# Routing between attention and experts: expert chosen from the logits, picks and residual additions rearranged over the engines

## What was changed

- The expert is chosen by comparing the logits less their maximum with zero, in one operation with the multiplication by the expert's number; the exponentials go to a tile of their own and give the gate's weight only (`weigh`), later.
- The 0/1 picks compare against the slot number without the overflow term. VectorE makes those of batch 0 in one operation in place of GpSimd's four, and those of batch 1 tile by tile; `pick_first` waits tile by tile.
- The output products of tiles 4 to 7 are issued and signalled tile by tile. For tiles 6 and 7 TensorE adds the residual into PSUM with an identity matmul; VectorE takes the statistics and normalises from PSUM, and ScalarE copies the sum to SBUF. Tiles 4 and 5 are still added on VectorE.
- The counting of batch 0 moves ahead of the last output products, and its slots are computed before batch 1's residuals.
- One `gelu` on a 128x4 tile ahead of the first expert.
- Batch 1's transposed rows use banks 0 and 7.

```diff
-        X1_BANKS = ((4, 5), (1, 6))
+        X1_BANK = {TB: 4, TB + 1: 5, TB + 2: 1, TB + 3: 6}
+        H2_BANKS = ((0, 1), (0, 7))
...
-                sp.wait_ge(x1_done, TB // 2 * (b + 1))
+                sp.wait_ge(x1_done, 2 + b)
+                if b:
+                    sp.wait_ge(x1_by_act, 1)
...
-            pool.wait_ge(slot_kept, 1)
-            for t in range(TB):
-                nc.gpsimd.tensor_scalar(picks[:, t], slot_no[:], g_one[:, 7, t:t + 1], None,
-                                        ALU.is_equal).then_inc(picks_by_pool, 1)
-                pool.wait_ge(picks_by_pool, t + 1)
-
...
-                e_b = gate_e[:, b * TB:(b + 1) * TB]
-                nc.scalar.activation(e_b, e_b, ACT.Exp).then_inc(gate_exp, 1)
+                ts = slice(b * TB, (b + 1) * TB)
...
 
             gate_exps(0)
...
+            for t in (TB + 2, TB + 3):
+                last = nc.scalar.copy(xres[:, t, :], bank[X1_BANK[t]][:, 0:D])
+            last.then_inc(x1_by_act, 1)
             act.wait_ge(cols_saved, 1)
...
-            nc.scalar.activation(h2T[:, 1, 0, :], bank[0][:], ACT.Identity, bias=h2_cols[:, 0, 1, 0:1],
+            nc.scalar.activation(h2T[:, 1, 0, :], bank[H2_BANKS[1][0]][:], ACT.Identity, bias=h2_cols[:, 0, 1, 0:1],
                                  scale=h2_cols[:, 1, 1, 0:1]).then_inc(h2T_by_act, 1)
...
             act.wait_ge(first_done, 1)
...
-            def residual(k, from_banks):
+            def residual(k, from_bank):
 
                 dve.wait_ge(wo_done, k + 1)
...
                     dve.wait_ge(xg_done, NT)
...
-                for i, from_bank in enumerate(from_banks):
-                    ts = slice(2 * k + i, 2 * k + i + n)
-                    y = bank[from_bank][:, 0:n * D].rearrange("p (t d) -> p t d", t=n)
-                    last = nc.vector.tensor_tensor(xres[:, ts, :], xres[:, ts, :], y, ALU.add)
-                last.then_inc(x1_done, 1)
+                ts = slice(2 * k, 2 * k + 2)
+                nc.vector.tensor_tensor(xres[:, ts, :], xres[:, ts, :],
+                                        bank[from_bank][:].rearrange("p (t d) -> p t d", t=2), ALU.add).then_inc(x1_done, 1)
                 dve.wait_ge(x1_done, k + 1)
+
+            def residual_of_tile(t):
+
...
+            def choose(b):
+                gates, tops, _, top, _, best, _, number, _, _ = of_batch(b)
+                ts = slice(b * TB, (b + 1) * TB)
...
                 dve.wait_ge(logits_done, b + 1)
                 link(nc.vector.tensor_reduce(top, logits, AX_X, ALU.max))
                 nc.vector.tensor_tensor(gates, logits, over_e(top), ALU.subtract).then_inc(gate_sub, 1)
-
-            def choose(b):
-                gates, tops, top, total, best, place, number, over, gate = of_batch(b)
+                dve.wait_ge(gate_sub, b + 1)
+                nc.vector.scalar_tensor_tensor(out=tops, in0=gates, scalar=0.0, in1=expert_no[:, ts],
+                                               op0=ALU.is_equal, op1=ALU.mult).then_inc(expert_marked, 1)
+                dve.wait_ge(expert_marked, b + 1)
+                link(nc.vector.tensor_reduce(best, tops, AX_X, ALU.max))
+                nc.vector.tensor_tensor(onehot[:, ts], tops, over_e(best), ALU.is_equal).then_inc(onehot_done, 1)
+                link(nc.vector.tensor_scalar(number, best, -float(CAP), float(E * CAP), ALU.mult, ALU.add))
+
+            def weigh(b):
+                _, _, exps, top, total, _, _, _, _, gate = of_batch(b)
...
                 dve.wait_ge(gate_exp, b + 1)
-                nc.vector.tensor_reduce(total, gates, AX_X, ALU.add).then_inc(exps_taken, 1)
-                nc.vector.tensor_reduce(top, gates, AX_X, ALU.max).then_inc(exps_taken, 1)
+                nc.vector.tensor_reduce(total, exps, AX_X, ALU.add).then_inc(exps_taken, 1)
+                nc.vector.tensor_reduce(top, exps, AX_X, ALU.max).then_inc(exps_taken, 1)
...
                 link(nc.vector.reciprocal(total, total))
-                link(nc.vector.tensor_tensor(gate, top, total, ALU.mult))
-                link(nc.vector.tensor_tensor(gates, gates, over_e(total), ALU.mult))
-                link(nc.vector.tensor_tensor(tops, gates, over_e(gate), ALU.is_equal))
-                link(nc.vector.tensor_tensor(tops, tops, expert_no[:, b * TB:(b + 1) * TB], ALU.mult))
-                link(nc.vector.tensor_reduce(best, tops, AX_X, ALU.max))
-                nc.vector.tensor_tensor(onehot[:, b * TB:(b + 1) * TB], tops, over_e(best),
-                                        ALU.is_equal).then_inc(onehot_done, 1)
-
-                link(nc.vector.tensor_scalar(number, best, -float(CAP), float(E * CAP), ALU.mult, ALU.add))
                 dve.wait_ge(tags_done, 1)
-                nc.vector.tensor_copy(h2x[:, b * TB:(b + 1) * TB, D + 1 + b], gate).then_inc(gate_tagged, 1)
-
...
+                nc.vector.tensor_tensor(h2x[:, b * TB:(b + 1) * TB, D + 1 + b], top, total,
+                                        ALU.mult).then_inc(gate_tagged, 1)
+
+            def number_tokens(b):
+
...
                 link(nc.vector.tensor_tensor(tops, counts, onehot[:, ts], ALU.mult))
                 link(nc.vector.tensor_reduce(place, tops, AX_X, ALU.add))
-                nc.vector.tensor_scalar(over, place, float(CAP), float(FAR), ALU.is_ge,
-                                        ALU.mult).then_inc(place_taken, 1)
                 nc.vector.tensor_tensor(number, place, number, ALU.add).then_inc(place_taken, 1)
...
+
+            def bound_tokens(b):
+
+                _, _, _, _, _, _, place, number, over, _ = of_batch(b)
+                link(nc.vector.tensor_scalar(over, place, float(CAP), float(FAR), ALU.is_ge, ALU.mult))
                 dve.wait_ge(gate_tagged, b + 1)
-                nc.vector.tensor_tensor(slot_i[:, ts], number, over, ALU.add).then_inc(slots_done, 1)
-                nc.vector.tensor_tensor(g_one[:, 7, ts], number, over, ALU.add).then_inc(slot_kept, 1)
+                nc.vector.tensor_tensor(slot_i[:, b * TB:(b + 1) * TB], number, over, ALU.add).then_inc(slots_done, 1)
+
+            def pick(lo, hi):
+                number = g_one[:, 4, lo:hi]
+                nc.vector.tensor_tensor(picks[:, lo:hi], number.unsqueeze(2).to_broadcast([P, hi - lo, CAP]),
+                                        slot_no[:].unsqueeze(1).to_broadcast([P, hi - lo, CAP]),
+                                        ALU.is_equal).then_inc(picks_by_dve, 1)
...
+            def x1_rows(t):
+                return bank[X1_BANK[t]][:, 0:D] if t >= TB + 2 else xres[:, t, :]
+
             def norm_pair(k):
...
-                row_stats(range(2 * k, 2 * k + 2))
+                for t in range(2 * k, 2 * k + 2):
+                    if t >= TB + 2:
+                        dve.wait_ge(wo_done, 2 + t - TB + 1)
+                    nc.vector.bn_stats(stats[:, t, :], x1_rows(t)).then_inc(stats_done, 1)
...
-                    nc.vector.tensor_scalar(h2[:, t, :], xres[:, t, :], meanvar[:, t, 0:1], rstd[:, t:t + 1],
+                    nc.vector.tensor_scalar(h2[:, t, :], x1_rows(t), meanvar[:, t, 0:1], rstd[:, t:t + 1],
...
-                nc.vector.tensor_scalar(h2T[:, b, c, :], bank[c][:], h2_cols[:, 1, b, c:c + 1],
+                nc.vector.tensor_scalar(h2T[:, b, c, :], bank[H2_BANKS[b][c]][:], h2_cols[:, 1, b, c:c + 1],
...
-            start_gates(0)
+            choose(0)
             norm(NG // 2 - 1, last_bank)
-            choose(0)
...
-            residual(2, X1_BANKS[0])
+            weigh(0)
+            number_tokens(0)
+            bound_tokens(0)
+
+            residual_of_tile(TB)
+            residual_of_tile(TB + 1).then_inc(x1_done, 1)
+            dve.wait_ge(x1_done, 3)
             norm_pair(2)
-            residual(3, X1_BANKS[1])
             norm_pair(3)
             normalise_pair(2)
-            place_tokens(0)
             normalise_pair(3)
             modulate_columns(1, 1)
-            start_gates(1)
+            dve.wait_ge(masks_done, 3)
+            pick(0, TB)
             choose(1)
-            place_tokens(1)
-
-            dve.wait_ge(slot_kept, 2)
-            nc.vector.tensor_tensor(picks[:, TB:], g_one[:, 7, TB:].unsqueeze(2).to_broadcast([P, TB, CAP]),
-                                    slot_no[:].unsqueeze(1).to_broadcast([P, TB, CAP]),
-                                    ALU.is_equal).then_inc(picks_by_dve, 1)
+            weigh(1)
+            number_tokens(1)
+            pick(TB, TB + 1)
+            bound_tokens(1)
+            for t in range(TB + 1, NT):
+                pick(t, t + 1)
+
             dve.wait_ge(first_done, 1)
...
-            def wo_half(k, banks, c):
-
-                b = 2 * k // TB
-                for t in range(2):
-                    q = (2 * k + t) % TB
-                    last = nc.tensor.matmul(bank[banks[t]][:, 0:D], attnT[DC * b + c][:, q * P:(q + 1) * P],
-                                            wo_ga[:, b, c, :], start=(c == 0), stop=(c == DC - 1))
-                return last
```

(103 more changed lines are left out.)

## What the kernel has to compute

```python
h = layernorm(x) * (1 + ca) + sa
x = x + ga * attention(h)
h = layernorm(x) * (1 + cb) + sb
gates = softmax(h @ w_gate);  idx1 = argmax(gates);  mask1 = one_hot(idx1, E)
locations1 = cumsum(mask1, axis=0) - mask1
mask1 = mask1 * (locations1 < capacity)
# token s goes to row locations1[s] of its expert, weighted by gates[s, idx1[s]]
h = gelu(einsum('ecd,edf->ecf', dispatched, w1))
x = x + gb * combined(einsum('ecf,efd->ecd', h, w2))
```

## Where the time went without the edit

| | before |
|---|---|
| median of 3 runs | 310.39 us (309.79 to 310.66) |
| the profiled execution: its own time / its span | 309.86 us / 308.1 us |
| TensorE busy (matmul) | 291.3 us, 95% |
| VectorE busy | 219.6 us, 71% |
| ScalarE busy | 166.8 us, 54% |
| GpSimd busy | 99.6 us, 32% |
| granted TensorE clock, mean | 0.995 of full speed |

### Profiler output for the unedited kernel

How to read it: one execution, slowest core, us unless ns; L and a number is a source line. 1 busy time by engine, 2 the same in 40 slices (tenths; PEclk the granted TensorE clock), 3 DMA queues, 4 the chain that set the end, 5 groups by cost and what they waited for, 6 DMA issues and landing times.

```text
span 308.1 us, 4760 instructions
## 1 busy us (share of the span) xinstructions
PE 291.3 (95%) x1735; PEld 152.4 (49%) x1735; DVE 219.6 (71%) x361; ACT 166.8 (54%) x327; POOL 99.6 (32%) x118
## 2 busy tenths in 40 slices
PE   7999999999999999999999999999979999999990
PEld 3544233333333343333343333354446789999980
DVE  7688889999989999899899999726785132322321
ACT  1134257787777887788877788776503212111200
POOL 6229600757348996000000000001017722222331
PEclk9999999999999999999999999999999999999998
DMA  7833630266994425825524530445123286011100
GB/s 207 311 81 109 196 82 27 71 153 256 308 258 157 153 72 199 269 61 182 164 71 146 189 120 24 136 176 181 58 68 104 88 244 222 27 33 34 34 31 29
DMA packets 25776, 41.05 MB, mean 133 GB/s; under 512 B 3669, under 2 KB 17269, under 8 KB 25626
## 3 DMA queue, kind: packets, MB, share of 16 engines
q1 hardware_dynamic: 23194, 32.75, 33.0%
q0 software_dynamic: 2560, 8.01, 8.4%
HBM read 29.85 MB, written 10.26 MB: 130 GB/s over the span
## 4 chain that ended last, share of the span: by engine, by line
PE 82%; DVE 9%; issue 2%; ACT 2%; DMA 2%; POOL 1%; SPq 0%; DVEq 0%; POOLq 0%; ACTq 0%
PE bank L1217 19%; PE bank L1245 18%; PE max_pair L1204 10%; PE max_pair L1490 9%; PE bank L1505 9%; DVE sb_negmax L838 4%; PE bank L1103 2%; PE max_pair L1072 2%; DMA sb_experts<-wmod_in 2%; PE bank L1447 1%; PE max_pair L1266 1%; PE bank L1126 1%; ACT sb_probs L709 1%; PE max_pair L1252 1%; DVE sb_stats L780 1%
## 5 line engine op out<-in xcount | busy, mean ns | idle before, releaser
L838 DVE TENSOR_REDUCE sb_negmax<-max_pair 128x2 f32<-128x1024 f32 x128 | 151.1, 1220 | 13.5 <-PE max_pair L1204 13.3
L709 ACT ACTIVATE sb_probs<-bank 128x512 f32<-128x512 f32 x250 | 130.2, 604 | 25.8 <-PE bank L1217 25.8
L1217 PE MATMUL bank<-sb_qx,sb_kx 64*128 64x512 f32 x250 | 85.2, 464 | 1.0 <-ACT sb_probs L709 0.9
L1245 PE MATMUL bank<-sb_probs,sb_vx 128*18 128x512 f32 x512 | 67.4, 598 | 0.7 <-ACT sb_probs L709 0.3
L1217 PEld LDWEIGHTS bank<-sb_qx,sb_kx 64*128 64x128 f32 x250 | 34.7, 184 | 63.8 <-ACT sb_probs L709 56.0
L1204 PE MATMUL max_pair<-sb_kx,sb_qx 62*128 62x512 f32 x256 | 57.2, 432 | 0.9 <-DVE sb_negmax L838 0.7
L564 POOL TENSOR_TENSOR sb_rstd<-sb_rstd,sb_minus_half 128x2 f32<-128x2 f32 x4 | 2.8, 712 | 106.2 <-DVE sb_rstd L979 106.2
L1204 PEld LDWEIGHTS max_pair<-sb_kx,sb_qx 62*128 62x128 f32 x256 | 24.9, 185 | 16.9 <-issue 6.8
L746 ACT ACTIVATE sb_late<-max_pair 128x512 f32<-128x512 f32 x16 | 9.6, 597 | 41.4 <-PE max_pair L1490 41.4
L1490 PE MATMUL max_pair<-sb_attn,sb_experts 128*128 128x128 f32 x256 | 29.8, 275 | 0.6 <-DVE sb_attn L1026 0.6
L1490 PEld LDWEIGHTS max_pair<-sb_attn,sb_experts 128*128 128x128 f32 x256 | 29.5, 192 | 1.0 <-issue 0.7
(11 more groups left out here) (186 smaller groups left out, 259.8 us busy)
## 6 DMA issues: line engine op xcount, KB each, us to landing
sb_experts<-w_in SPq DMA_DIRECT2D x16, 1024.0 KB, 5.1
sb_qx<-qx_scratch SPq DMA_DIRECT2D x30, 128.0 KB, 2.4
qx_scratch<-sb_experts POOLq DMA_DIRECT2D x2, 1024.0 KB, 4.9
sb_kx<-kx_scratch SPq DMA_DIRECT2D x30, 64.0 KB, 2.0
qx_scratch<-sb_experts POOLq DMA_DIRECT2D x3, 512.0 KB, 4.3
routed_scratch<-sb_experts POOLq DMA_DIRECT2D x1, 1040.0 KB, 6.5
sb_probs<-routed_scratch SPq DMA_DIRECT2D x8, 130.0 KB, 2.2
sb_x<-x_in SPq DMA_DIRECT2D x2, 512.0 KB, 4.6
```

The source lines that it names most:

```text
L709: nc.scalar.activation(probs[:, j % 2, i, :], tile_bank[n][:], ACT.Exp, scale=SCALE).then_inc(tile_taken, 1)
L838: nc.vector.tensor_reduce(negmax[:, g % 2, :, i, j], max_pair[n % 2][:], AX_X, ALU.max, negate=True).then_inc(slot_taken, 1)
L1217: nc.tensor.matmul(tile_bank[n][:], kx[rows_h, g % SLOTS, j * P:(j + 1) * P].bitcast(F32R), qx[rows_h, g % SLOTS, i // HALVES, :].bitcast( ...
L1245: last = nc.tensor.matmul(o_bank[32 * i:32 * i + WIDE, :], vx[:, at:at + WIDE], probs[:, j % 2, i, :], start=(j == 0 and g % 2 == 0), stop ...
```

## Forecast, written ahead of the run

One chain of mutual waits among TensorE, VectorE, ScalarE and GpSimd, including TensorE's padding, was taken to bound the stretch from attention to first expert. Gains of 0.85 us (0.1 us earlier normalisation included) and 0.3 us gave 1.2 us less: 309.2 us, range 308.6 to 310.1.

## Timing with the edit

The kernel now needs 0.53% less time.

The changed kernel takes 308.84 us (median of 4, 308.69 to 309.35), the kernel before, run beside it, 310.52 us (median of 4): a ratio of 0.9947, 95% interval 0.9925 to 0.9969. In a second comparison (9 and 28 executions) it was 309.0 against 310.7 us, ratio 0.9961 (0.9942 to 0.9980). By the ratios it is faster by about 0.4 to 0.5%, 1.2 to 1.7 us; the medians are 1.7 us apart in both comparisons.

The account below looks back on a forecast made before the run.

Parts of the forecast that it names:

- The sum: From the end of the attention to the first expert: 0.85 us and 0.3 us won at two meetings, 1.2 us less.
- the second pair of padding matmuls: First meeting, at batch 1's output products: variances ready at 228.6 us, before TensorE asks; padding starts at 229.1, 0.85 us sooner.
- the second meeting: Products of batch 1's picks: TensorE's 1.8 us of padding covers the one-hot and picks, 0.3 us more won.
- the table load was off the path: ScalarE's table load ahead of the first expert: loading it earlier was to change nothing, being off the path.
- the routed rows still land before TensorE needs them: GpSimd's scatters: without 2.74 us of picks the last comes about 2 us sooner, so TensorE need not wait for rows.
- the earlier last normalisation: Ahead of batch 1's output products: six short operations replace the reciprocal's wait, so the last normalisation starts 0.1 us sooner.
- The other side: At batch 1's variances: PSUM statistics and longer products end later, 0.9 us of passes uncovered, about 311.4 us; slower given 0.09.

## Looking back

### Why the prediction was right

The forecast was 309.2 us, 1.2 us below the 310.39 us known then; measured were 308.84 against 310.52 us, and 309.0 against 310.7 us in a longer comparison. Two traces of the changed kernel show 1.10 and 1.20 us in the stage that the change touches, counted from the last value matmuls of the attention (the landmark) to the steady run of the experts. The mechanism was the one forecast. The sum had luck in it: 1.34 us were won up to the first expert, and 0.24 us of them were lost again in a wait that the forecast had excluded. The medians lie 1.7 us apart; the other 0.5 us appear in no trace, and whether they are noise stays open.

**The main cause is that TensorE no longer waits 1.27 us for the variances of batch 1.** The forecast let the second pair of padding matmuls (those whose results nobody reads) start 0.85 us sooner, since TensorE's 12 passes (output products and the added identity matmuls) and the first pair would now cover VectorE's work; it starts 0.80 us sooner, and the transpositions behind it 0.91 us. These 0.91 us add up: from the first padding instruction to the transpositions TensorE takes 3.43 us in place of 5.06, the count of batch 0 (0.11 us) has moved away, and the four added passes cost 0.83 us. With the residual part alone put back, the wait returned (1.47 us), the transpositions came 0.88 us later, the steady run of the experts 0.87 us, and the kernel took 310.17 us, where the changed kernel took 309.0 and the kernel before 310.7 us beside it. Of these 0.88 us, 0.56 us belong to the two additions that TensorE makes into PSUM, 0.32 us to the signal after each tile's product: with the additions alone put back the wait was 1.13 us and the kernel took 309.96 us.

**At the second meeting, the gate of batch 1, 0.37 us were won; 0.3 were forecast,** since TensorE was to wait neither for the one-hot nor for the picks. Ahead of the count of batch 1 TensorE's lead over the kernel before is 0.87 us, at the count 1.07 and at the last picks' matmuls 1.24. With batch 1's choice alone put back to the exponentials, the count started 0.21 us later and the kernel took 309.57 us. At the first expert the lead is 1.34 us; the last 0.1 us is that the picks' matmuls take 1.95 us in place of 2.05.

**GpSimd's part and the table load brought nothing by themselves.** With GpSimd's four comparisons and the late table load put back together, the first expert started at the same 21.42 us after the landmark, the rows of expert 1 within 0.08 us of the changed kernel, and the kernel took 309.70 us. That the table load was off the path was forecast. The forecast also let the last scatter gain from the picks that GpSimd loses (2.74 us); with them back it came only 0.11 us later.

**The step that failed: "the routed rows still land before TensorE needs them", with the last scatter about 2 us sooner.** The scatter came 0.82 us sooner by the clock, 1.32 us against the landmark. The forecast left out two pieces. The slots are computed later against the count than before (1.43 us after its first matmul in place of 1.15), since the picks of the first tile stand ahead of them on VectorE. And GpSimd starts its first scatter 0.83 us after the slots are done, where it used to be amid a series with 0.30 us between scatters. There was also no slack to begin with: in the kernel before, TensorE's weight load already waited 0.40 us for the rows of expert 1, and its matmul began with that load. The rows had to come as much sooner as TensorE did, and came 1.10 us sooner where TensorE was 1.34 us ahead. TensorE now waits for them, 0.24 us in the profile, so this way sets the 1.10 us that the stage gains. With the slots computed ahead of the picks TensorE's wait was gone and the steady run began 0.16 to 0.26 us sooner, though the first expert began 0.16 us later; the kernel's time, 309.16 us, is too coarse to show it.

**A small term that did not arrive:** the earlier last normalisation, 0.1 us in the sum. Its 0.10 us reach ScalarE's copy (4.18 us after the landmark, before 4.28), but the products behind it start at 4.91 us in both. What holds them, the product issued just ahead or the added wait, was not tried. In its place the second padding pair, without a stop ahead of it, takes 0.11 us less (1.71 in place of 1.82).

**The other side** (statistics from PSUM and longer tile products end later than the additions did, 311.4 us) did not come: the last variances end at 229.27 us and the second padding pair, which waits for them, starts at 229.67 us without a stop. Counted from the landmark they are ready 0.17 us later than forecast, which the slack covered. VectorE's statistics take 0.42 us a tile from SBUF or PSUM. Its normalisation takes 0.41 us from SBUF and 0.54 us from PSUM. The Trainium skill, "VectorE: DVE Perf Modes", section "Why PSUM operands drop a tier", says that a float32 operand in PSUM keeps VectorE from its double rate; the trace agrees in direction, 0.13 us for 256 elements. TensorE's transpositions behind these normalisations did not wait for them.

### What to carry to other kernels

Where two engines meet, ask which one waits: extra passes on the engine that waits are cheap as long as they are shorter than the wait they remove, even if it is the busiest engine of the page; once the wait is gone, look for the chain that ran beside it, here the slots, scatters and reloads, and see whether its first operation can go ahead of work that costs less when late (here the slots ahead of the last picks: 0.16 us lost at the first expert, 0.3 to 0.4 us won up to the rows of the next, by one trace). For gains of a few tenths of a microsecond in a kernel of 310 us, compare traces from a landmark ahead of the change; the times here could not separate the variants.

### What the runs showed of the hardware

- After 3.71 us of idle time GpSimd began its indirect DMA 0.83 us after the slots were done, and after 1.03 us of idle time 0.84 us (GpSimd's picks put back); in a series the gap was 0.30 us and each took 0.97 us.
- From the first of the eight padding instructions to the transpositions behind them TensorE took 3.43 us without a stop (0.43 an instruction). With a stop of 1.27, 1.47 or 1.13 us in the middle (the kernel before, the residual part put back, TensorE's additions put back) it took 5.06, 5.16 and 4.84 us: a stop cost 0.26 to 0.36 us more than the idle time that the profile shows. The granted clock was full in all four stretches.
- The load of ScalarE's gelu table took 1.28 us:

```profile
236.76 1.28 ACT L741 ACT_TABLE_LOAD   x1
238.06 0.20 ACT L741 ACTIVATE sb_c_exp<-sb_cT 128x4 f32<-128x4 f32 x1
```

The Trainium skill, "ScalarE: Activation LUTs", section "What ACT_TABLE_LOAD costs", gives 1283 ns for it, and the trace agrees. It adds a drain of about 1380 ns; here the activation began 0.02 us behind the load. In the kernel before it began 1.04 us behind it, when TensorE's result was there, so neither shows such a drain.
